# SyncE's order of transfers in a one-core covariance attention kernel: refills four pairs behind the stores, with a catch-up at each image's end

**Profiler page.** One profiled execution on the slowest core, in us unless ns is written; L12 is line 12 of the kernel. 1 busy time (PEld: TensorE's weight loads), 2 busy tenths in 40 slices (PEclk: granted clock), 3 DMA queues, 4 the chain that ended last, 5 costly groups with the idle time before them and its releaser, 6 DMA issues.

```text
span 1317.9 us, 18887 instructions
## 1 busy us (share of the span) xinstructions
PE 1048.2 (80%) x7392; PEld 360.6 (27%) x7392; DVE 430.5 (33%) x483; ACT 476.3 (36%) x578; POOL 604.6 (46%) x263
## 2 busy tenths in 40 slices
PE   4688887968879798697988859888796787978875
PEld 2223232322323222232232312323232232232321
DVE  1142342423324242242423413234232242323333
ACT  1243342423424243242433424334242342424333
POOL 0064562625536364362645616356262462626547
PEclk9899798988979889797998988989898797998988
DMA  9999999999999999999999999999999999999979
GB/s 364 403 369 419 408 419 419 416 419 391 419 421 419 420 419 418 415 419 420 404 417 418 417 417 416 413 420 416 417 417 416 390 420 413 416 419 419 417 295 360
DMA packets 139533, 538.22 MB, mean 408 GB/s; under 512 B 8224, under 2 KB 8384, under 8 KB 139456
## 3 DMA queue, kind: packets, MB, share of 16 engines
q1 hardware_dynamic: 139456, 537.04, 100.7%
HBM read 268.57 MB, written 268.44 MB: 407 GB/s over the span
## 4 chain that ended last, share of the span: by engine, by line
issue 52%; POOL 42%; PE 3%; DVE 1%; POOLq 1%; ACT 0%; ACTq 0%
POOL ring L213 42%; PE ps_out L263 1%; PE ps_y L248 1%; DVE ring L395 1%; POOLq L212 1%; PE ps_t L233 0%; PE ps_s L240 0%; POOLq L78 0%; DVE tT L389 0%; ACT t_sb L320 0%; ACT ring L338 0%; POOL shift L206 0%; PE ps_s L275 0%; PE ps_s L270 0%; ACT t_sb L345 0%
## 5 line engine op out<-in xcount | busy, mean ns | idle before, releaser
L213 POOL TENSOR_TENSOR ring<-ring,shift 128x1024 f32<-128x1024 f32 x240 | 565.3, 2356 | 678.0 <-ACT shift L338 678.0
L395 DVE SCALAR_TENSOR_TENSOR ring<-ps_out,weights_sb,ring 128x1024 f32<-128x1024 f32 x256 | 325.6, 1272 | 494.4 <-PE ps_out L263 494.4
L263 PE MATMUL ps_out<-y_sb,v_sb 32*128 32x512 f32 x2048 | 351.8, 687 | 81.3 <-DVE ring L395 43.7
L338 ACT ACTIVATE shift<-ps_out,weights_sb 128x1024 f32<-128x1024 f32 x240 | 267.3, 1114 | 332.5 <-POOL ring L213 246.9
L248 PE MATMUL ps_y<-ring,weights_sb 128*32 128x512 f32 x2048 | 288.1, 687 | 0.0
L233 PE MATMUL ps_t<-ring,weights_sb 128*32 128x512 f32 x2048 | 257.5, 622 | 17.7 <-DMA ring<-in_x_dram 10.3
L240 PE MATMUL ps_s<-tT 128*128 128x129 f32 x1024 | 153.3, 294 | 126.0 <-DVE tT L389 126.0
L389 DVE STREAM_TRANSPOSE tT<-t_sb 128x512 f32<-128x512 f32 x128 | 91.2, 712 | 338.6 <-ACT t_sb L320 338.6
L240 PEld LDWEIGHTS ps_s<-tT 128*128 128x128 f32 x1024 | 128.1, 196 | 238.9 <-DVE tT L389 238.9
L263 PEld LDWEIGHTS ps_out<-y_sb,v_sb 32*128 32x128 f32 x2048 | 100.6, 197 | 318.5 <-issue 148.6
L325 ACT ACTIVATE y_sb<-ps_y,weights_sb 128x512 f32<-128x512 f32 x128 | 87.9, 686 | 215.0 <-PE ps_y L248 215.0
(11 more groups left out here) (24 smaller groups left out, 50.2 us busy)
## 6 DMA issues: line engine op xcount, KB each, us to landing
ring<-in_x_dram SPq DMA_DIRECT2D x256, 1024.0 KB, 12.6
out_dram<-ring SPq DMA_DIRECT2D x256, 1024.0 KB, 14.7
weights_sb<-in_weights_dram SPq DMA_DIRECT2D x1, 98.0 KB, 2.0
w_sb<-in_w_wT_dram SPq DMA_DIRECT2D x1, 32.0 KB, 2.0
```

Source lines behind the costliest of these rows:

```text
L213: pool.tensor_tensor(block_x, block_x, shift_of(image, k), ALU.add).then_inc(shift_added, 1)
L263: mm = pe.matmul(ps_out[:, q, :], v_sb[rows, bass.ts(k, P)], y_sb[rows, n % 2, :], start=True, stop=True)
L338: act.activation(shift_of(image, k), ps_out[:, 2 * ACT_HALF:2 * ACT_HALF + 2, :], ACT.Identity, bias=w_bias[:, k:k + 1]).then_inc(wy_copie ...
L395: dve.scalar_tensor_tensor(out=block_x, in0=ps_out[:, 2 * DVE_HALF:2 * DVE_HALF + 2, :], scalar=w_bias[:, k:k + 1], in1=block_x, op0=ALU.a ...
```

**Starting point.**

| | us |
|---|---|
| median of 3 runs | 1341.48 |
| the profiled execution, its time | 1319.69 |
| its span in the profile | 1317.9 |
| TensorE (PE) busy | 1048.2 (80%) |
| GpSimd (POOL) busy | 604.6 (46%) |
| ScalarE (ACT) busy | 476.3 (36%) |
| VectorE (DVE) busy | 430.5 (33%) |
| DMA queue q1: 537.04 MB | 100.7% of 16 engines' span |

**Computes.**

```python
xf = x.reshape(b, c, m)                                   # 16, 256, 16384
g_x = einsum('ic,bcm->bim', g_w, xf) + g_b[None, :, None]
t = einsum('ic,bcm->bim', theta_w, xf) + theta_b[None, :, None]
mu = mean(t, axis=-1)
sigma = einsum('bim,bjm->bij', t, t) / m - mu[:, :, None] * mu[:, None, :]
attn = softmax(sigma / sqrt(ic), axis=-1)
y = einsum('bij,bjm->bim', attn, g_x)
w_y = einsum('ci,bim->bcm', w_w, y) + w_b[None, :, None]
return (w_y + xf).reshape(b, c, h, w)
```

**Patch.** The constant LOAD_LAG is four in place of two. Behind the last store of each image, and behind the store after which the last refill of the program may follow, all refills that are still owed are issued, each after the wait for its own slot's store. There are 256 pairs and 24 slots, so 232 refills. Which pair goes to which slot, the waits of the other engines and the bytes stay as they were.

```diff
+    REFILLS = IMAGES * PAIRS - SLOTS
-    LOAD_LAG = 2
+    LOAD_LAG = 4
...
-            def refill(image, p):
-
-                s = slot(image, p)
-                sp.wait_ge(stored[s], marks(image, p))
-                ahead, pair = divmod(p + SLOTS, PAIRS)
-                load(after(image, ahead), pair)
-
-            def traffic(image, refills=range(PAIRS)):
-                for p in range(PAIRS):
-                    store(image, p)
-                    if p in refills:
-                        refill(*((image, p - LOAD_LAG) if p >= LOAD_LAG else
-                                 (after(image, -1), p - LOAD_LAG + PAIRS)))
+            def refill(g):
+
+                (i, p), (later, pair) = divmod(g, PAIRS), divmod(g + SLOTS, PAIRS)
+                image = divmod(i, CYCLE)
+                sp.wait_ge(stored[slot(image, p)], marks(image, p))
+                load(divmod(later, CYCLE), pair)
...
-            for i in range(IMAGES):
-                image = i // CYCLE, i % CYCLE
-
-                behind = LOAD_LAG if i == 0 else 0
-                left = max(0, min(PAIRS, (IMAGES - i) * PAIRS - SLOTS + LOAD_LAG))
-                traffic(image, range(behind, left))
+            refilled = 0
+            for g in range(IMAGES * PAIRS):
+                i, p = divmod(g, PAIRS)
+                store(divmod(i, CYCLE), p)
+                catch_up = p == PAIRS - 1 or g == REFILLS - 1
+                free = g + 1 if catch_up else g + 1 - LOAD_LAG
+                while refilled < min(free, REFILLS):
+                    refill(refilled)
+                    refilled += 1
```

**Outcome.** Change in run time: +0.67%.

| | before | after |
|---|---|---|
| median, us (20 runs each) | 1335.81 | 1336.26 |
| lowest to highest, us | 1317.2 to 1404.63 | 1332.72 to 1341.24 |
| ratio, with its 95% interval | | 1.0067 (1.0039 to 1.0095) |
| profiled execution, its time, us | 1319.69 | 1338.7 |
| its span, us | 1317.9 | 1336.9 |

By the ratio the change makes the kernel 0.67% slower. The kernel before scatters more than the changed one, and the ratio leaves out nine of its 20 runs, those from 1337.71 us on, so it stands above 1 although the two medians are nearly the same.

What follows compares the result with a forecast made beforehand. The prediction took the transfers to bound the kernel, so only stretches without a ready transfer could change. It summed +4 us at the start, +1 in the middle and -5 at the end to 0: 1339 us, range 1327 to 1352.

Steps and rivals of the forecast that it cites:

- What bounds the kernel is the transfers.: Whole kernel: time is the bytes plus stretches with no transfer ready; DMA share 1.02 at 416 GB/s where undisturbed.
- The start: First refill moves behind the fifth store; two loads fewer fill the holes, up to 5 us more, taken as +4 us.
- The middle: Between images: later last load balanced by later first store, 12 transfers still between; closer first stores cost +1 us in all.
- The slower path that it named: Transitions: TensorE waits 5 us in most of 15, plus 1 to 2 us holes; about 1360 us; slower by over 1%: 0.16.
- The end: Last refill moves from behind the 234th to the 232nd store, lands 5 us earlier; last image starts sooner, -5 us.
- The catch-up: Between images: the next image's first store stands two loads later, behind it; no separate cost was entered in the sum.

Runs made afterwards that it cites:

- early last refills alone: Against the kernel before: lag two throughout, no catch-up at image ends, only the catch-up behind the 232nd store added; median 1325.50 us, ratio 0.9980.

**Why the prediction was wrong.**

The main cause: the change puts the loads of the next image's last pairs two stores later in SyncE's order. TensorE needs the last pair for the last theta tile, and on that tile hang the image's statistics and, through them, every output of the next image. With the last pair's load put back to its old place behind the tenth store, the loads of the two pairs before it drawn forward with it, and the five stores at each image's beginning and all catch-ups kept, the kernel took 1323.83 us (ratio 0.9972, 0.9943 to 1.0001). With these loads left late and the five stores taken apart instead it took 1337.21 us (1.0060, 1.0033 to 1.0088), as slow as the full change (1.0067, 1.0039 to 1.0095).

In the kernel before, the chain of work that ended last has these pauses of GpSimd, behind the last additions of two images three apart (start us, us):

```profile
600.58 20.85 issue
...
843.04 20.84 issue
```

- **"What bounds the kernel is the transfers."** This is the step that failed first: it left out that the engines take as long. The 33.6 MB of an image take 80.1 us at the 419 GB/s of an undisturbed stretch. GpSimd's last additions of two images three apart end at 600.58 and 843.04 us, where the two pauses shown above begin: 80.8 us an image. TensorE's idle stretches ahead of theta matmuls in between are 0.81 and 1.89 us, so about 79.9 us an image are left for the engines without any wait for a load (an estimate from these rows). A saturated DMA row (share 1.02) said that the transfers had no slack; it did not say that the engines had any.

- **The start, forecast at +4 us.** The hole was larger (3.0 MB fewer moved in 60 to 100 us, 7 us), but no cost of it could be seen. The kernel with the last pair's load put back moved 1.9 MB less than the kernel before in the same stretch, and its fifth image began at 378.77 us against 378.41 us. At the start 24 pairs lie loaded in the ring, so a refill that comes late meets no one who waits. With the old lag for image 0 alone the ratio was 1.0088, against 1.0067 for the full change; but that kernel has a new hole one image later, so it decides nothing here. What the hole costs further on stays open.

- **The middle, forecast as neutral, +1 us.** This is the term of the sum that was set too low. In the two profiles GpSimd's 14 pauses between images grew by 13.6 us, from 303.1 to 316.7 us. The prediction counted the transfers between the last pair's load and the next image's first store, 12 before and 12 after, and took their balance for the answer: 30 us for the transfers against about 21 us from the load to the first output. In the passage of the changed kernel that has the wait of 2.39 us, 33.1 us lie between the issue of that load (438.78 us) and GpSimd's first addition (471.88 us), 18.5 us of them until it landed: there was no margin. That balance keeps the transfers fed; with the catch-ups taken away the kernel took 1370.97 us (1.0352), so it is worth having. But the outputs do not start when SyncE's order has room for them; they start when the last theta tile is done. The prediction saw this wait once, 2.85 us ahead of theta matmuls in the kernel before, and let it pass as already there. In the 14 passages TensorE's idle time ahead of an image's last theta tile went from 5.55 us (3 times) to 13.3 us (8 times), and in a passage with such a wait the 16 matmuls behind it took 3.48 us in place of 1.90 us. That passage was 4.4 us longer than a quiet one of the kernel before.

- **The slower path that it named.** Its mechanism was the right one, at about 1360 us: a wait of 5 us in most of 15 passages, plus holes of 1 to 2 us behind the first stores that then stand closely together. The waits were 0.6 to 2.5 us, in 8 of 14 passages. The grouped stores do not make holes by themselves: with the last pair's load put back they are still there, and the transfers ran at 418 GB/s behind them. In its sum the prediction had 1 us for the holes and nothing for the wait.

- **The end, forecast at -5 us.** A refill drawn forward in the order still waits until its own slot's store has landed. With the early last refills alone the last load went out at about 1245 us, not before the 1241.55 us of the kernel before, and the ratio was 0.9980 (0.9922 to 1.0037). The step that failed took the place in the order for the time of issue. It also took for granted that the last image waits for that load: in the kernel before TensorE stood idle 0.22 us ahead of that tile, and in the full change the last image's pause fell from 20.42 to 18.84 us, so at most 1.6 us were gained there.

- **The catch-up.** It was taken as free. With a lag of two it costs 2.1% (1353.82 us, 1.0214): three loads took 10.33 us to issue, since the last waits for a store issued just before, and the next image's first store went out only behind them. The Trainium skill, DMA: Bandwidth & Descriptors, section "Anatomy of one DMA — SWDGE (gpsimd) path", says that the DMA engines never wait on semaphores and that such waits happen on the issuing sequencer before dispatch. The trace agrees with it: SyncE issued nothing else in these 10.33 us.

The forecast of 1339 us lies near the measured median of 1336.26 us, but it said no change, and the ratio says 0.67% slower. That it came so near is luck: +4 us at the start and -5 us at the end, neither of which was found at that size, cancelled each other in the sum.

What stays open: TensorE's waits ahead of the last theta tiles explain 8 us of the 19 us between the two profiles directly. Slower matmuls explain more in the passages looked at, but no run separates wait and clock: leaving out the passages in which the loop starts a new round, those without a wait had pauses of 19.0 to 19.3 us (six) and 20.8 to 20.9 us (four) before, and of 20.7 to 20.9 us (all five) after. The two profiled executions are also further apart (1.4%) than the ratio (0.67%), so their difference holds some scatter, and the medians of all 20 runs differ by only 0.45 us; the surer contrast is that of the two kernels above with the loads early and late, measured together, where every run of the one was faster than every run of the other. Which of the three loads matters was not tried. With the last pair's load early TensorE still stood idle 12.1 us ahead of theta matmuls, but only 1.0 us of it ahead of an image's last tile; the longest two of the rest, 3.33 and 2.92 us, stand ahead of the last tile but one and in front of that run's longest pauses (30.3 us), so that kernel may still pay for a late load.

**What to carry to other kernels.**

When the transfers are reordered, ask of each load who needs it last and what hangs on that: the loads that gate a serial stage (here those of an image's last pairs) should keep their place, whatever is done with the others. A DMA queue that is full shows that transfers have no slack, not that the engines have some; compare the period of both before a hole or a wait is called free. A lag and a catch-up behind it have to be tried together: here each alone cost 2% to 3.5%, both together 0.67%.

**What the hardware showed.**

TensorE took longer after some waits and not after others. In the profile after, 16 theta matmuls behind an idle stretch of 2.39 us took 3.48 us, against 1.90 us without one; but behind 1.50 us of idle time at another image's end they took 1.92 us, and so they did behind 2.39 us in the kernel without the catch-up at image ends. The granted clock of the passage at 448.50 to 471.80 us after, and of a quiet one in the run with the early last refills alone:

```profile
448.50:471.80 23.30, 14.91 (x95) 5.57 (x98) 3.75 (x9) 4.25 (x8) 0.00 (x0) 0.76 1.03 420
```

```profile
443.30:462.20 18.90, 12.89 (x95) 5.16 (x98) 3.78 (x9) 4.25 (x8) 0.00 (x0) 0.82 1.03 420
```

The clock has two levels, 1.2 and 2.4 GHz; 0.76 and 0.82 are mixtures of them. Passages without any wait for a load came in both lengths too, 18.96 and 20.8 us.

The passages in which the loop starts a new round, every third, are longer in both kernels. In them TensorE stood idle ahead of its first expand matmuls for 5.24, 5.11, 5.08 and 5.10 us before and 5.72, 5.08, 5.03 and 5.18 us after, against 0.66 to 0.69 us in the others; the profile names no releaser, and no run here changed the loop.

With a lag of four a load also takes longer from issue to landing, 17.7 us in place of 12.6 us at the median, while the rate of an undisturbed stretch stays at 419 GB/s. Before, then after:

```profile
ring<-in_x_dram SPq DMA_DIRECT2D x256, 1024.0 KB, 12.6
```

```profile
ring<-in_x_dram SPq DMA_DIRECT2D x256, 1024.0 KB, 17.7
```

One transfer takes 2.5 us of an undisturbed stretch, so 12.6 us are about five of them and 17.7 us about seven (an estimate): a deeper queue brought no rate, only a longer way for each load. It is not the cost by itself, since the kernel with the last pair's load put back had the same 17.7 us and its ratio to the kernel before was 0.9972.
